# Ten one-hot embedding tables: last tiles laid out like all the others

### What is the reference?

```python
VOCABS = [12500, 6250, 2500, 1250, 625, 250, 1000, 500, 200, 100]
embs = [jnp.dot(x, w) for x, w in zip(xs, ws)]
emb_sum = sum of embs
q_emb   = sum of jnp.dot(x ** 2, w ** 2)
fm_ans = 0.5 * (emb_sum ** 2 - q_emb)
return jnp.concatenate([fm_ans] + embs, axis=-1)      # 1024 x 704
```

### What does the change do?

Every `x` and every table is padded with rows of zeros to whole tiles, and the partition-by-partition layout runs over all tiles, the last among them. The row pitch of `x` grows by one tile. There is no `x_end`, no load of weights for a last tile, and no rule that keeps a last tile by itself: tables 8, 5, 7, 3, 6 and 0 are cut in fewer chunks and counts. The launch function on the host is unchanged: with `TILES` one higher and `TAIL` zero, its own padding gives `x` whole tiles and the weights one more column of tiles that is never loaded. The rest of the diff is in the general loop, which does not run.

```diff
-TILES = [-(-v // P) for v in VOCABS]
-TAIL = [-(-(v - P * (tiles - 1)) // 16) * 16 if tiles > 1 else P for v, tiles in zip(VOCABS, TILES)]
+N_TILES = [-(-v // P) for v in VOCABS]
+TILES, TAIL = [n + 1 for n in N_TILES], [0] * NT
 ORDER = [
-    (8, [[1, 1]]),
+    (8, [[2]]),
     (9, [[1]]),
-    (5, [[1, 1]]),
+    (5, [[2]]),
     (4, [[2, 2, 1]]),
-    (7, [[2, 1, 1]]),
-    (3, [[2, 2, 2], [2, 1, 1]]),
+    (7, [[2, 2]]),
+    (3, [FULL, [2]]),
     (1, [FULL] * 6 + [[1]]),
-    (6, [[2, 2, 2, 1, 1]]),
-    (0, [FULL] * 12 + [[1, 1]]),
+    (6, [FULL]),
+    (0, [FULL] * 12 + [[2]]),
     (2, [FULL, [2, 1, 1, 1, 1], [1, 1, 1, 1, H]]),
 ]
@@ plan_counts
-            if joined and (chunk.tail or sum(c.n for c in joined) + chunk.n > most or
+            if joined and (sum(c.n for c in joined) + chunk.n > most or
                            len(chunk.halves) < len(joined[0].halves)):
@@ rec_kernel
-    x_dram = [x[0:P * (n - 1)].rearrange("(p t) b -> p (t b)", p=P) if n > 1 else None
-              for n, x in zip(TILES, xs)]
-    x_end = [x[max(P * (n - 2) + rows, 0):P * (n - 1) + rows] for n, rows, x in zip(TILES, TAIL, xs)]
+    x_dram = [x.rearrange("(p t) b -> p (t b)", p=P) for x in xs]
@@ sync
                 sp.dma_start(in_ring(load.at, load.length),
-                             x_end[load.table][:, load.first:load.first + load.width] if load.tail else
                              x_dram[load.table][:, at:at + load.length]
                              ).then_inc(x_landed[load.land], 16)
@@ scalar
-                at, w, landed = group.tile * D, w_dram[group.table], w_landed[group.whole]
-                straight = group.tiles - 1 if group.before else group.tiles
-                if straight:
-                    act.dma_start(whole[group.whole][:, 0, 0:straight, :], w[:, at:at + straight * D]
-                                  ).then_inc(landed, 16)
-                if group.before:
-
-                    before, rows = group.before, P - group.before
-                    end = whole[group.whole][:, 0, straight, :]
-                    w_end = w[:, at + straight * D:at + group.tiles * D]
-                    act.dma_start(end[before:P], w_end[0:rows]).then_inc(landed, 16)
-                    act.dma_start(end[0:before], w_end[rows:P]).then_inc(landed, 16)
+                at, n = group.tile * D, group.tiles
+                act.dma_start(whole[group.whole][:, 0, 0:n, :], w_dram[group.table][:, at:at + n * D]
+                              ).then_inc(w_landed[group.whole], 16)
 
             def square(group):
-                act.wait_ge(w_landed[group.whole], 16 * W_LOADS[group.g])
+                act.wait_ge(w_landed[group.whole], 16 * (group.g // WHOLES + 1))
```

More of the change, by code:

```diff
@@ L70, in __init__ @@
         self.first, self.width = (half or 0) * HALF, len(self.halves) * HALF
-        self.tail = tile + n == TILES[table]
         self.group = self.count = None
@@ L113, in __init__ @@
         self.tiles, self.end = at, k + len(self.chunks)
-        self.before = P - TAIL[table] if tile + at == TILES[table] > 1 else 0
-        self.loads = 1 + (self.tiles > 1) + 1 if self.before else 1
 def plan():
@@ L126, in plan @@
             k, tile = groups[-1].end, tile + groups[-1].tiles
-        assert tile == TILES[table] and lists[-1][-1] == (H if table == LAST else 1)
+        assert tile == N_TILES[table]
     return groups
@@ L191 @@
 END = [max(g.end for g in GROUPS if g.place == n) for n in range(NT)]
-W_LOADS = [sum(other.loads for other in GROUPS[:group.g + 1] if other.whole == group.whole)
-           for group in GROUPS]
-FLAG_MAX = P * sum(TILES) * BATCH
+FLAG_MAX = P * sum(N_TILES) * BATCH
 def due(k, after):
@@ L281, in rec_kernel @@
         gw_landed = sem("gw_landed")
-        gz_landed = sem("gz_landed")
         gx_ready = sem("gx_ready")
@@ L356, in _ @@
             with sp.If(odd != 0):
-                base = zeros = 0
+                base = 0
                 for t in range(NT):
[L359 to L377, removed]
+                    with sp.Fori(0, N_TILES[t]) as i:
+                        sp.wait_ge(g_multiplied, base + i + 1)
+                        sp.dma_start(in_ring(0, BATCH), x_dram[t][:, bass.ds(i * BATCH, BATCH)]
+                                     ).then_inc(gx_landed, 16)
+                        sp.dma_start(g_weights[:, 0, :], w_dram[t][:, bass.ds(i * D, D)]
+                                     ).then_inc(gw_landed, 16)
+                    base += N_TILES[t]
                 sp.wait_ge(g_done, 1)
@@ L616, in _ @@
             with pe.If(odd != 0):
-                with pe.Fori(0, sum(TILES)) as i:
+                with pe.Fori(0, sum(N_TILES)) as i:
                     pe.wait_ge(gx_landed, 16 * (i + 1))
@@ L720, in add_tile @@
                         dve.wait_ge(g_added, base + i + 1)
[L722 to L726, removed]
+                    with dve.Fori(0, N_TILES[t]) as i:
+                        add_tile(i)
+                    base += N_TILES[t]
                     g_link(nc.vector.tensor_tensor(emb_sum, emb_sum, emb, ALU.add))
```

### What did one profiled run look like?

The page is one execution under the profiler, slowest core; times in us unless marked ns, Lnnn a source line. Parts: engine busy times, 40 slices in busy tenths (PEclk is TensorE's granted clock), DMA queues, the critical chain, the costliest instruction groups (busy, mean ns, idle before and its releaser), DMA issues.

```text
span 276.5 us, 2773 instructions
## 1 busy us (share of the span) xinstructions
PE 219.0 (79%) x894; PEld 154.3 (56%) x894; DVE 222.7 (81%) x144; ACT 226.3 (82%) x284; POOL 117.5 (42%) x83
## 2 busy tenths in 40 slices
PE   0449978699998867968886887887688788689995
PEld 0327746477776555646664654654555565566752
DVE  3677967887798888878978978977987987999873
ACT  0758799899998788989868868867877877899984
POOL 0446665866324109347324134134044041083925
PEclk9995899999999999999999999999999999999999
DMA  6999999999999999999999999999999999999996
GB/s 247 424 406 425 410 433 422 418 430 428 419 423 424 430 415 409 432 428 419 429 421 432 421 427 427 425 421 423 422 428 433 424 413 424 409 417 408 406 399 230
DMA packets 17391, 113.93 MB, mean 412 GB/s; under 512 B 3168, under 2 KB 4448, under 8 KB 11232
## 3 DMA queue, kind: packets, MB, share of 16 engines
q1 hardware_dynamic: 11952, 106.96, 92.5%
q10 hardware_dynamic: 5424, 6.79, 6.8%
HBM read 110.85 MB, written 2.88 MB: 411 GB/s over the span
## 4 chain that ended last, share of the span: by engine, by line
DMA 66%; issue 14%; ACT 11%; PE 5%; ACTq 1%; POOLq 1%; POOL 1%; DVE 0%; SPq 0%
DMA x_ring<-in_x_dram 57%; DMA whole<-in_w_dram 9%; ACT is_set L414 8%; PE sums L552 4%; ACT whole L406 1%; POOLq L209 1%; PE sums L569 1%; POOL is_one L532 1%; ACT turned L425 1%; ACTq L393 1%; ACT results L430 0%; ACTq L401 0%; DVE is_one L648 0%; ACTq L400 0%; ACT turned L474 0%
## 5 line engine op out<-in xcount | busy, mean ns | idle before, releaser
L648 DVE TENSOR_SCALAR_CACHE_REDUCE is_one<-x_ring 128x4096 uint8<-128x4096 f32 (+2 forms) x64 | 218.9, 3436 | 46.2 <-DMA x_ring<-in_x_dram 44.7
L414 ACT ACTIVATE is_set<-x_ring 128x2048 fp32r<-128x2048 uint32 (+2 forms) x112 | 191.1, 1709 | 31.4 <-DMA x_ring<-in_x_dram 31.3
L552 PE MATMUL sums<-is_set,low 128*128 128x512 f32 x396 | 135.1, 423 | 54.2 <-ACT is_set L414 48.5
L552 PE MATMUL sums<-is_set,high 128*128 128x512 f32 x396 | 127.6, 404 | 0.0
L552 PEld LDWEIGHTS sums<-is_set,low 128*128 128x128 f32 x396 | 69.6, 193 | 93.9 <-issue 41.7
L508 POOL CAST high<-whole 128x1024 fp32r<-128x1024 f32 (+5 forms) x31 | 27.1, 874 | 141.9 <-ACT whole L406 141.9
L552 PEld LDWEIGHTS sums<-is_set,high 128*128 128x128 f32 x396 | 76.6, 193 | 18.7
L510 POOL TENSOR_TENSOR low<-whole,high 128x1024 fp32r<-128x1024 f32 (+5 forms) x31 | 60.7, 1960 | 2.5
L414 ACT ACTIVATION_READ_ACCUMULATOR is_set<-x_ring 128x1 f32 x112 | 21.1, 188 | 0.0
L406 ACT ACTIVATE whole<-whole 128x512 f32<-128x512 f32 (+5 forms) x31 | 16.6, 535 | 5.2 <-DMA whole<-in_w_dram 5.2
L521 POOL TENSOR_TENSOR total<-total,turned 128x1024 f32<-128x1024 f32 x8 | 19.2, 2402 | 0.0
(11 more groups left out here) (38 smaller groups left out, 14.8 us busy)
## 6 DMA issues: line engine op xcount, KB each, us to landing
x_ring<-in_x_dram SPq DMA_DIRECT2D x39, 2048.0 KB, 20.8
x_ring<-in_x_dram SPq DMA_DIRECT2D x20, 512.0 KB, 17.9
x_ring<-in_x_dram SPq DMA_DIRECT2D x6, 1024.0 KB, 21.2
whole<-in_w_dram ACTq DMA_DIRECT2D x19, 256.0 KB, 9.9
x_ring<-in_x_dram SPq DMA_DIRECT2D x3, 1536.0 KB, 21.7
out_dram<-results SPq DMA_DIRECT2D x9, 256.0 KB, 9.1
x_ring<-in_x_dram SPq DMA_DIRECT2D x4, 256.0 KB, 14.0
whole<-in_w_dram ACTq DMA_DIRECT2D x2, 192.0 KB, 6.5
```

Of the source, the lines that this page charges most:

```text
L414: nc.scalar.activation(is_set[chunk.k % SETS][:, 0:length], in_ring(chunk.place, length).bitcast(U32), ACT.Sign, accum_out=set_counts[:, c ...
L552: last = nc.tensor.matmul(sums[:, summing(n, half), :], w, x[:, at:at + HALF], start=first, stop=False, skip_group_check=True)
L648: nc.vector.tensor_scalar(is_one[c % 2][:, 0:length], in_ring(at, length), 1.0, None, ALU.is_equal, ALU.add, accum_out=one_counts[:, c:c + ...
```

### What were the times without the change?

| | |
|---|---|
| median of 3 runs | 278.0 us (277.96 to 278.21) |
| span of the profiled execution | 276.5 us |
| launch to end beyond the span, as the difference of the two | 1.5 us |
| PE busy | 219.0 us (79%) |
| DVE busy | 222.7 us (81%) |
| ACT busy | 226.3 us (82%) |
| POOL busy | 117.5 us (42%) |
| moved by DMA | 113.93 MB, mean 412 GB/s |
| read from HBM | 110.85 MB |
| instructions | 2773 |

### What happened to the run time?

The edit hardly moved the run time (-0.32%).

The kernel after took 277.27 us in the median of 7 runs (277.03 to 277.29), the kernel before 278.04 (277.96 to 278.25); the ratio is 0.9968, 95% interval 0.9958 to 0.9977. That is 0.3% faster. (The ratios here compare the faster executions of each kernel alone; it matters for one kernel, the one called reports.) In a later comparison of the same two kernels it was 0.9970 (0.9960 to 0.9981). The span of the profiled execution fell from 276.5 to 275.5 us.

What follows compares the result with a forecast made beforehand. The prediction took the DMA engines' work, plus the start and some 8.4 us behind the last load of x, as the bound. Span 276.5 - 0.92 = 275.6 us, with 1.5 us around it 277.1 us; own range 276.8 to 277.6.

Steps and rivals of the forecast that it cites:

- Bytes and packets: DMA traffic: same bytes loaded, 1680 of 17391 packets fewer, so some 15,711 after.
- The price of a packet: DMA engines: 8.8 ns a packet beside its bytes, estimates 8.4 to 11.2; 1680 packets over 16 engines give 0.92 us.
- The first way: Packet cost from both queues' packets, MB and shares of the engines' span: 8.8 ns.
- The sum: Whole kernel: span 276.5 - 0.92 = 275.6 us, with 1.5 us around it 277.1 us against the median of 278.0.
- The 1.5 us around the span: Time outside the profiled span, added to the forecast span of 275.6 us to give 277.1 us.
- The end: Last chunks on ACT and PE: whole gain taken though PE's backlog may follow partly; lower bound 0.4 us.
- Rival (a): Packets cost less than their time under way, or PE's backlog holds the end: 0.4 us gain, 277.6 us; chance 0.25.
- The ring: Ring of x tiles: tightest at loading tiles 41 to 44, 1.1 tiles or 1.4 us left queued; costed at nothing.
- Rival (b): Queue runs dry at tiles 41 to 44, up to 1.6 us without data: 278.7 us; chance 0.11.
- The row pitch: Layout of x in HBM: tables 8, 5, 7 and 6 get power-of-two pitches, 8 to 32 KiB; no loss expected.
- Rival (c): Power-of-two row pitches halve the HBM rate; table 6 would cost 9.9 us more: 287 us; chance 0.02.
- A term beside the path: ACT's busy time: six merged chunks save 1.2 us, counted at nothing while loads of x end the waits.

Runs made afterwards that it cites:

- reports: Kernel after with each load of x issued as four DMAs over 32 partitions each: 515.9 us, ratio to the kernel before 1.839.
- x_8k: Kernel after with each four-tile load of x issued as two DMAs of 8 KiB a partition: 280.07 us, ratio to the kernel before 1.0074.
- all_three: w_pairs plus the first half of the last mask moved from POOL to DVE and larger loads at the last table's start: 278.9 us, ratio to before 1.0031.
- w_pairs: Kernel after with seven pairs of weight groups loaded in one DMA each and one DVE mask buffer instead of two: 277.39 us, ratio to before 0.9976.
- w_first: Kernel after with the first table's weights alone in three DMAs, all others in one: 281.83 us, ratio to the kernel before 1.0127.
- w_one: Kernel before with the host placing the last tiles' zero weight rows, so one DMA brings each group's weights: 277.5 us, ratio to before 0.9978.
- ends_apart: Kernel after with chunks and loads cut as before, last tiles of x by themselves: 278.3 us, ratio to the kernel before 1.0009.
- first_merged: ends_apart with tables 8 and 5 each loaded as one load of two tiles: 277.48 us, ratio to the kernel before 0.9979.

### Why was the prediction right?

*Bytes and packets.* 113.9 MB as before and 15,710 packets against 15,711 forecast; queue 1 with 11,088 and queue 10 with 4,608, as worked out.

*The price of a packet.* 8.8 ns from the earlier trace rows, 8.4 from the earlier trace rows; x_8k gave 7.7 by time and 8.4 by trace. The first way takes the time under way for the cost, and reports shows that this can be wrong by a factor of two; what bears it out is x_8k. The upper end of 11.2, from the earlier trace rows, was too high; why that stretch gave more is open. The smaller figure that was worked out from the Trainium skill ("DMA: Bandwidth & Descriptors", "Why small descriptors are slow (HBM only)") is under half of what these runs show.

*The sum.* 0.92 us were forecast; the last load of x came 1.0 us earlier and the span is 1.0 us shorter; the timed gain is 0.77 us by the medians and 0.0032 x 278 = 0.9 by the ratio (0.6 to 1.2). The 1.5 us around the span are too small: in the executions listed with their span it is 1.7 to 1.8 (all_three apart). The sum is right all the same: a span of 276.5 goes with some 278.2 us in the executions listed, so it is as much too long for the median of 278.0.

*The end.* "I take the whole gain" held: PE's backlog did not keep any of it. Rival (a), that the end or cheap packets would leave 0.4 us, fell in both halves here. w_pairs and all_three show how near it is: there the next 0.5 us of loads stayed behind, by the traces once at DVE's buffer and once at PE.

*The ring.* The place was right, tiles 41 to 44, and the wait ended at 53.6 us instead of 55.2, with 2.0 tiles left instead of 1.1. Rival (b) did not happen. But its cover was named by halves. The prediction put it first on ACT's four merged chunks and said of the weights that they come earlier "if anything". The runs show the single DMA of the first table's weights as a cover that is needed: without it w_first runs dry behind tile 22, all but dry again at tiles 41 to 44, and loses 4.6 us, although it has the merged chunks. What these are worth was not tested in a ring that holds 18 tiles. A step costed at nothing was worth five times the forecast gain to the kernel that holds the other step.

*The row pitch.* That large pitches cost nothing held for all that was tried, up to 512 KiB. What the prediction left out is the small case: taking single tiles out of rows of two, which the change makes possible and at once avoids by merging tables 8 and 5. Rival (c) named tables 8 and 5 for a pitch that is a power of two, and priced table 6 alone; w_one, ends_apart and first_merged show that at 8 KiB it is worth some 0.6 us when half of each row is skipped.

*A term beside the path.* ACT's busy time was to fall by 1.2 us and fell by 0.7 (226.3 to 225.6). It cost nothing either way.

So of the 0.9 us, the weights have 0.45 (w_one by its trace) to 0.6 (by its time), and the rest is the merged loads of x. The layout of x itself gives nothing, and it loses some 0.6 us where tables 8 and 5 aren't merged.

### What carries over to other kernels?

Where the DMA engines are busy throughout, count the packets, reports among them, price one from the throughput of two full stretches, and believe the result even when it is a third of a percent. Before two edits are costed one by one, ask what each covers for the other: a small load that is queued early decides through one engine when a ring comes free, and here two small DMAs more were enough to empty the queue. And when loads end earlier, look at what is second at the end before more is taken away.

### What did the runs show of the hardware?

- A DMA packet costs 7.7 to 8.4 ns of its engine beside its bytes, reports counted as packets, seen with pieces of 8 KiB (x_8k) and of 4 KiB.
- Loads cut over the partitions (32 each, four in a row) run at 215 GB/s (reports), cut over columns (two in a row, all 128 partitions each) at 419 (x_8k).
- A stream of single 4 KiB pieces that skips every other 4 KiB fell to 286 GB/s over 2 us at the start (ends_apart); 4 KiB pieces without gaps ran at 421 (w_one), whole 8 KiB pieces at 416.
- The compare of 128 x 1024 floats with 1, written as 16-bit floats, took 0.69 us on DVE and 2.77 on POOL.
